# Ln and Exp over four score blocks at a time instead of two, in three of four image pairs

### What does this kernel compute?

```python
pos = 1.0 + x * (1.0 + 0.5 * x * (1.0 + x / 3.0))
neg = 1.0 / (1.0 - x * (1.0 - 0.5 * x * (1.0 - x / 3.0)))
s = where(x >= 0, pos, neg)      # x = logits - max(logits), so x <= 0
attn = s / sum(s)
out = attn @ v
```

```python
h = relu(x @ W1[e] + b1[e])      # e = 0..3, 1024 wide
y[e] = h @ W2[e] + b2[e]
```

### Which lines change?

In the first pair nothing changes. In the second to fourth pair, Ln and Exp are issued once for four blocks, behind the last of them, over a stretch of the ring four blocks long; the semaphore values that Exp and the weighting wait for are counted in these groups. The weightings, the squares, the polynomials, the ring and the places stay as they are.

```diff
--- before.py
+++ after.py
@@ -298,6 +298,13 @@
 
             return k // 4 % 2, k // 8, k // 2 % 2, k % 2
 
+        def together(b):
+
+            return 2 if b == 0 else 4
+
+        def groups_upto(b, k):
+            return sum(16 // together(other) for other in range(b)) + (k + 1) // together(b)
+
         def units(g):
 
             return [t * UNITS + (g - first) // 2 for t, first in enumerate(FFN_FROM) if 0 <= g - first < PER_PAIR and (g - first) % 2 == 0]
@@ -642,15 +649,17 @@
 
             def log_of(b, k):
 
+                count = together(b)
                 act.wait_ge(poly_ready, at(b, 16, k + 1))
-                first = (16 * b + k - 1) % P_RING
-                part = probs[:, first:first + 2]
+                first = (16 * b + k + 1 - count) % P_RING
+                part = probs[:, first:first + count]
                 nc.scalar.activation(part, part, ACT.Ln, bias=6.0).then_inc(ln_ready, 1)
 
             def invert(b, k):
-                act.wait_ge(ln_ready, at(b, 8, (k + 1) // 2))
-                first = (16 * b + k - 1) % P_RING
-                part = probs[:, first:first + 2]
+                count = together(b)
+                act.wait_ge(ln_ready, groups_upto(b, k))
+                first = (16 * b + k + 1 - count) % P_RING
+                part = probs[:, first:first + count]
                 nc.scalar.activation(part, part, ACT.Exp, scale=-1.0).then_inc(probs_ready, 1)
 
             def halves(b, a):
@@ -729,10 +738,10 @@
                 for b, k in of_kind(g - AFTER["square"], "gap"):
                     square(b, k)
                 for b, k in of_kind(g - AFTER["log"], "gap"):
-                    if k % 2:
+                    if (k + 1) % together(b) == 0:
                         log_of(b, k)
                 for b, k in of_kind(g - AFTER["invert"], "gap"):
-                    if k % 2:
+                    if (k + 1) % together(b) == 0:
                         invert(b, k)
 
         @block.vector
@@ -1101,7 +1110,7 @@
             def weigh(step, place):
                 _, b, a = step
                 img, o = a // 2, a % 2
-                pe.wait_ge(probs_ready, at(b, 8, 2 * a + 2))
+                pe.wait_ge(probs_ready, groups_upto(b, 4 * a + 3))
                 pe.wait_ge(v_ready, at(b, 2, 2))
                 for c in range(2):
                     for half in range(2):
```

### What does the profiler show before the change?

How to read it: one execution, slowest core, us unless ns; L and a number is a source line. 1 busy time by engine, 2 the same in 40 slices (tenths; PEclk the granted TensorE clock), 3 DMA queues, 4 the chain that set the end, 5 groups by cost and what they waited for, 6 DMA issues and landing times.

```text
span 559.5 us, 8804 instructions; the slowest of 8 cores (551.2 to 559.5 us)
## 1 busy us (share of the span) xinstructions
PE 485.0 (87%) x2984; PEld 403.8 (72%) x2984; DVE 352.2 (63%) x573; ACT 294.4 (53%) x423; POOL 275.6 (49%) x267
## 2 busy tenths in 40 slices
PE   4479859584597999998788999999999999999994
PEld 1247437363376898896666898887888899999993
DVE  1255875753779776478898785479876664782301
ACT  0226167891127667942277779434598865322251
POOL 3029999940022346895244444342446445546662
PEclk9879769587579999997999999999999999999998
DMA  6867889899024554798365658993578566899751
GB/s 148 239 161 237 246 231 238 234 270 224 15 60 150 151 180 125 105 208 275 97 145 170 177 164 153 179 292 97 162 171 302 155 196 193 223 217 293 243 172 30
DMA packets 63947, 102.56 MB, mean 183 GB/s; under 512 B 22048, under 2 KB 24736, under 8 KB 63904
## 3 DMA queue, kind: packets, MB, share of 16 engines
q1 hardware_dynamic: 56144, 76.77, 52.8%
q0 software_dynamic: 6656, 25.17, 16.0%
q10 hardware_dynamic: 1104, 0.07, 0.1%
HBM read 76.00 MB, written 18.48 MB: 169 GB/s over the span
## 4 chain that ended last, share of the span: by engine, by line
PE 67%; DVE 13%; issue 6%; ACT 5%; DMA 5%; SPq 2%; POOL 1%; POOLq 0%; DVEq 0%; ACTq 0%
PE ps L986 19%; PE ps L988 16%; PE ps L987 16%; PE ps L1072 5%; PE ps L1110 3%; PE ps L1011 3%; DMA x<-in_xT 2%; DVE lows L805 2%; DMA q_st<-lt_l 2%; PE ps L1025 1%; PE ps L1020 1%; DVE probs L817 1%; SPq L435 1%; ACT probs L640 1%; ACT probs L648 1%
## 5 line engine op out<-in xcount | busy, mean ns | idle before, releaser
L533 POOL TENSOR_TENSOR hid_l<-hid,hid_h 128x396 fp32r<-128x396 f32 x128 | 141.9, 1112 | 220.9 <-DVE hid_h L897 174.8
L684 ACT ACTIVATE hid<-ps,b1s 128x396 f32<-128x396 f32 x128 | 75.9, 593 | 136.4 <-PE ps L988 136.2
L986 PE MATMUL ps<-xn_h,wf 128*128 128x396 f32 x256 | 95.2, 372 | 5.0 <-issue 5.0
L986 PE MATMUL ps<-hid_h,wf 128*128 128x396 f32 x256 | 93.8, 366 | 0.3 <-DVE yw L903 0.3
L987 PE MATMUL ps<-xn_l,wf 128*128 128x396 f32 x256 | 89.4, 349 | 0.0
L988 PE MATMUL ps<-xn_h,wf 128*128 128x396 f32 x256 | 89.4, 349 | 0.0
L987 PE MATMUL ps<-hid_l,wf 128*128 128x396 f32 x256 | 88.0, 344 | 0.0
L988 PE MATMUL ps<-hid_h,wf 128*128 128x396 f32 x256 | 88.0, 344 | 0.0
L817 DVE SCALAR_TENSOR_TENSOR probs<-probs,ps 99x792 f32<-99x792 f32 x64 | 61.3, 975 | 24.0 <-ACT probs L640 23.8
L805 DVE TENSOR_REDUCE lows<-ps 99x4 f32<-99x788 f32 x64 | 59.9, 969 | 16.6 <-PE ps L1072 16.6
L897 DVE CAST hid_h<-hid 128x396 fp32r<-128x396 f32 x96 | 39.7, 417 | 44.9 <-ACT hid L684 44.6
(11 more groups left out here) (116 smaller groups left out, 742.0 us busy)
## 6 DMA issues: line engine op xcount, KB each, us to landing
wf<-w_halves SPq DMA_DIRECT2D x232, 256.0 KB, 4.2
w_halves<-wf POOLq DMA_DIRECT2D x16, 1024.0 KB, 7.5
stage<-in_w POOLq DMA_DIRECT2D x16, 512.0 KB, 10.0
x_odd<-in_xT SPq DMA_DIRECT2D x2, 1188.0 KB, 10.4
q_st<-qc_h SPq DMA_DIRECT2D x12, 198.0 KB, 9.3
k_st<-ka_h SPq DMA_DIRECT2D x12, 198.0 KB, 8.7
out_rows<-rows SPq DMA_DIRECT2D x32, 52.0 KB, 2.9
x<-in_xT SPq DMA_DIRECT2D x6, 198.0 KB, 10.0
```

The costliest lines, as they stand in the source:

```text
L533: nc.gpsimd.tensor_tensor(hid_l[:, c % H_RING], hid[:, c % H_RING], hid_h[:, c % H_RING].bitcast(F32), ALU.subtract).then_inc(hidl_ready, 1)
L684: nc.scalar.activation(hid[:, c % H_RING], ps[:, U0 + c % 2, 0:N], ACT.Relu, bias=b1s[:, expert_of(c), c % FB:c % FB + 1]).then_inc(hid_re ...
L986: mm(place, wh, mh, start=start, stop=False)
```

### What were the times without the change?

| | before |
|---|---|
| median of 3 runs | 566.0 us (563.11 to 567.97) |
| profiled execution, time | 561.33 us |
| its span, slowest core | 559.5 us (cores 551.2 to 559.5) |
| TensorE busy | 485.0 us, 87% |
| VectorE busy | 352.2 us, 63% |
| ScalarE busy | 294.4 us, 53% |
| GpSimd busy | 275.6 us, 49% |
| Ln (L648), Exp (L654) | 32 each, 49.0 us each |
| chain that ended last | TensorE 67%, VectorE 13%, issue 6%, ScalarE 5%, DMA 5% |

### Faster or slower?

The kernel now needs 3.3% more time.

The changed kernel took 583.56 us (median of 4 runs, 581.54 to 585.81), the kernel before 564.56 us (562.76 to 567.97). The ratio is 1.033, with a 95% interval of 1.0263 to 1.0398: 19 us slower.

The account below looks back on a forecast made before the run. TensorE was taken to bound the kernel where the change acts. The terms summed as 566.0 + 2.2 + 0.4 + 0.5 - 1 = 568.1, forecast as 568.0 us, with a range of 563 to 574 us.

Parts of the forecast that it names:

- 2.87 us for four blocks: ScalarE, three later pairs: one Ln or Exp of four blocks should take 2.87 us, at 0.85 ns an element plus about 0.19 us.
- saving of 4.6 us of ScalarE's busy time: Three later pairs: 24 fewer Ln and Exp instructions save 4.6 us of ScalarE.
- the freed time is almost all off the path: Three later pairs: TensorE bounds, so almost none of the 4.6 us saved on ScalarE is on the path.
- The 1 us that the forecast took off for ScalarE's shorter queue: A shorter ScalarE queue may give back 1 us, subtracted in the sum.
- stops of 2.2 and 0.4 us: Last weightings of the second and fourth pairs: TensorE stalls of about 2.2 us and 0.4 us.
- the 2.7 us by which Exp would end later: Groups of four blocks: probs come up to 2.7 us later, from waiting for the last two blocks and longer Ln and Exp.
- an allowance for an earlier start: End of the fourth pair: Ln and Exp dropped ahead let the queue start earlier, so the stall was taken as 0.4 us.
- the others have more slack: Weightings other than those ending the second and fourth pairs have more slack; no stall was added for them.
- only at a tight weighting: Probs up to 2.7 us later cost time only where a weighting follows Exp closely, as with 0.5 us of slack.
- 0.5 us for relus: Relus queued behind 2.87 us meet TensorE's two banks, with about 3.3 us of other matmuls between: 0.5 us in all.
- The rival of the forecast: Relus behind two long instructions miss their bank: 12 groups at 1.3 us, about 585 us; slower by over 1%: chance 0.17.

### Why was the prediction wrong?

The forecast was 568.0 us, no change that counts; the measured time is 583.56 us against 564.56, 3.3% slower.

**The main cause.** Ln and Exp of all four blocks stand together behind the fourth block in ScalarE's fixed order and hold it for 5.7 us instead of 3.06. The squares, relus and weights that come behind them are late, and TensorE, which was nearly full there, stops at nine places for 11.8 us more than before (two other waits are 2.1 us shorter). After some stops the granted clock is lower for a while, and that costs about as much again: in the mean of the eight cores of the profiled executions TensorE is not busy for 12.0 us more and busy with the same matmuls for 11.8 us more. It is shown by two runs. With the same groups and waits but only half the columns in Ln and Exp, so that ScalarE was held 3 us, the kernel took 563.99 us against 564.83 before. With all the columns, but in instructions of two blocks one behind the other, it took 587.69 us. The waiting for the fourth block and the size of the instruction are thereby out as main causes. The loss of clock goes with the stops in these runs: TensorE was busy 488.8 us in the first and 496.8 in the second, against 486.1 before and 497.9 in the changed kernel. Single executions differ in this by a few us.

**Right: the cost and the worth of ScalarE's work.** The forecast had 2.87 us for four blocks from the rows of 1584 and 792 elements; measured were 2.85. Its saving of 4.6 us of ScalarE's busy time was too high: it fell by 2.4 us in the mean of the cores, since neighbouring instructions overlap by about 0.1 us. It also said that the freed time is almost all off the path. With half the columns, and so with 37 us of ScalarE's work dropped, the kernel gained only 0.3%; that kernel also waited for the fourth block, so the two are shown together. The 1 us that the forecast took off for ScalarE's shorter queue was seen nowhere by itself.

The Trainium skill, page "ScalarE: Activation LUTs", section "What ACT_TABLE_LOAD costs", gives 0.833 ns an element and "Back-to-back ACTIVATEs overlap by ≈ 93 ns". The traces agree with the first and come near the second: (2850 - 1531) ns over 1584 elements is 0.833 ns, and the square behind a 2.85 us Exp starts 2.74 us after the start of the Exp, 0.11 us before its end.

**Right: the last weighting of the second pair; near, but not worked out, that of the fourth.** Forecast were stops of 2.2 and 0.4 us; the traces show 2.14 and 0.20. The method was to take the end of Exp and the start of the weighting in the timeline before, and to set the slack between them against the 2.7 us by which Exp would end later. It was good for the second pair. For the fourth it gives 2.7 - 1.2 = 1.5 us; the 0.4 was an allowance for an earlier start, so that it came near is in part luck.

**Wrong: "the others have more slack".** So the forecast set all other weightings at nothing. The third pair's first weighting started at 304.53 us, right behind an Exp that ended at 304.43, with a gap of 2.66 us before it instead of 1.42. Only the slack of the last weightings had been worked out from starts and ends; for the others no slack was worked out.

**Missing, and the step that failed: the squares.** The forecast said that the later inverses cost "only at a tight weighting", beside 0.5 us for relus, and so put the squares at nothing. It looked at who reads the output of Exp and at the relus, and not at the third user of the same engine. A score block's square stands behind the Exp of an earlier group; the polynomial behind the square frees the PSUM bank; the next score matmul waits for that bank. In the second pair the square started at 226.05 us behind a Ln, a relu and an Exp, and the score matmul stopped for 1.91 us. Such stops came three times in the second pair (gaps of 4.3 us in all where there had been 0.8, so 3.5 us more) and once in the fourth (0.85 us more), and in the third a weighting waited in the same way for its bank (1.11 us more). That is 5.5 us for a term that the forecast did not have.

**Mis-sized: the relus, 0.5 us in all.** A relu behind one long instruction was allowed for, with about 3.3 us of other matmuls for TensorE meanwhile. At the first group of the fourth pair Ln had waited for the polynomial until 415.37 us, so Exp at 418.26 followed it with nothing between, and the relu came at 421.02, 5.65 us after the start of Ln. TensorE worked on with other matmuls until 419.78 us and then stopped for 1.95 us. The rival of the forecast, that the relus miss their bank by 1.3 us at each of the 12 groups, 585 us in all, came close in its total by luck and had the wrong parts: one direct relu wait, of 1.95 us, one of 0.9 us that a relu caused by way of VectorE, and the rest at score blocks, weightings and the clock.

**Missing: the clock.** I added stops to the time and nothing else; about half of the loss is the clock's. In the changed kernel the matmuls right behind the 1.95 us stop took longer (timeline of TensorE, core 3):

```profile
421.74 0.57 PE L995 MATMUL ps<-xn_h,wf 128*128 128x396 f32 x1 [1.95 <-ACT hid L693]
422.10 0.53 PE L996 MATMUL ps<-xn_l,wf 128*128 128x396 f32 x1
...
426.25 0.34 PE L996 MATMUL ps<-xn_l,wf 128*128 128x396 f32 x1
```

0.53 us is the length at the half clock (1.2 GHz), 0.34 us that at the full one (2.4 GHz). With the fourth pair alone changed, the same stops left the clock at 1.00, and the stretch with the fourth pair's attention took 108.68 us; in the changed kernel it took 110.21 us, against 105.30 us before. So the stops of that stretch cost 3.4 us and the clock 1.5 us.

The Trainium skill, page "TensorE: Matmul & The Clock Gate", Part 1 ("What's actually happening"), says that the gate's watch over activity is "free-running" and does not reset when a kernel starts. The traces fit that, though they do not prove it: the same stop at another moment of the execution left the clock alone.

**What stays open.** By single pairs the loss is 7.4 us for the second (572.26 us) and 3.3 us for the fourth (568.09 us). The third was not run alone; from TensorE's 1300th to its 1700th matmul its cores took 65.2 to 66.5 us against 61.1 to 61.2 before, about 5 us. With the 1.5 us of clock in the fourth pair these are 17 us of the 19. The single pairs' losses are uncertain themselves: the ratios' intervals are 1.0064 to 1.0156 and 1.0025 to 1.011. Where the other 2 us lie, and how the second pair's loss divides into stops and clock in a given run, the runs do not settle: the clock there differs from core to core. In the changed kernel's profiled execution two cores, 6 and 7, were granted a clock of 0.79 in the mean from 175 to 232 us, where the other six had 0.94 to 1.00. For most of that time it was 0.81, which is neither of the two levels, and they had it in stretches from 72 us on, ahead of any changed instruction. It cost them little: they took 81.5 and 84.6 us for the second pair's attention, the others 80.1 to 81.7.

### What carries over to other kernels?

When work is gathered into one place of an engine that keeps its order, list every instruction that stands behind it there, not only those that read its output, and ask for each who waits for it and with how much slack: here the output's readers were foreseen, and the squares that free a score bank were not. An engine that is idle a quarter of the time can still stop a full TensorE by holding one place too long; what counted here is how long the others had to wait for their turn, so the small work spread out was better than the same work in one run, though the one run had fewer fixed costs. Where TensorE is full and its clock high, add a price for the clock to the new stops. Over the whole kernel it was as large as the stops here, but for a single stop it is a chance and not a certainty: one stop of 2 us cost 1.5 us more in one kernel and nothing in another.

### What did the runs show of the hardware?

Two Ln or two Exp of 1584 elements issued one behind the other without a wait between took 2.94 us in all, one of 3168 took 2.85: joining them saved 0.09 us, not the 0.19 us that the lengths for 792 and 1584 elements (0.86 and 1.53 us) give as the fixed cost of one instruction, as the next instruction starts before the last has ended (226.05 us for a square behind an Exp of 223.31 plus 2.85 us). The same stop of 2.0 us, in which TensorE waited for a relu, was followed by 3.4 us at the half clock in all eight cores of one kernel, and by none in all eight of another, which reached it 7 us earlier (at 414.32 us, not 421.74, on core 3); in a third, with instructions of two blocks, seven of the eight cores had it. A third level of the granted clock, 0.81, was seen beside 0.50 and 1.00: the expert matmuls of core 7 took 0.37 us under it, against 0.34 at 1.00 and 0.53 at 0.50.
